# Other slots for the residual gather, the statistics, the quantised products and the splits of a transformer layer

## The edit

Items of a slot may now carry a fraction, which orders them within the slot over all tables; before, the tables stood one behind the other in each slot. The second half of the diagonal (`diag`, 1) is an item of its own behind `qrow` 1. The tables of the slots are new:

```diff
 def table(*rows):
-    items = {s: [] for s in range(SLOTS)}
-    for name, arg, s in rows:
-        items[s].append((name, arg))
-    return items
+    return sorted(((s, name, arg) for name, arg, s in rows), key=lambda row: row[0])
...
-H_ITEMS = table(("load", 0, 36), ("base", 0, 40))
-W_ITEMS = table(("wload", 0, 2), ("wabs", 0, 44), ("wsum", 0, 45), ("wsum", 1, 45),
-                ("tern", 0, 51), ("tern", 1, 53), ("wT", 0, 54), ("wT", 1, 55), ("wT", 2, 58), ("wT", 3, 59))
+H_ITEMS = table(("load", 0, 52), ("base", 0, 57))
+W_ITEMS = table(("wload", 0, 2), ("wabs", 0, 42), ("wsum", 0, 44), ("wsum", 1, 44.1),
+                ("tern", 0, 46.5), ("tern", 1, 53.5), ("wT", 0, 50), ("wT", 1, 54), ("wT", 2, 58), ("wT", 3, 60))
...
 R_ITEMS = preparation(xT=(0, 0, 1, 1), q=((2, 3), (4, 5), (6, 7), (16, 17)),
-                      k=((18, 19), (22, 23), 27, 27), v=(46, 46, (47, 48), (49, 50)),
-                      xsum=2, sq=(6, 18), sk=(24, 28), absq=20, diag=28, qrow=(29, 30), stat=(37, 41),
-                      fold=42, split=(44, 45, 52, 55), stage=52)
+                      k=((18, 19), 27, 27, 27), v=(48, 48, 48, (49, 50)),
+                      xsum=2, sq=(6, 17.5), sk=(27.1, 27.2), absq=18, diag=27.3, qrow=(22, 24), stat=(29, 30),
+                      fold=31, split=(34, 36.5, 51, 54), stage=50)
 F_ITEMS = feed_forwards(proj=(8, 9, 10, 11, 12, 13, 14, 15), rstd=16,
-                        xq=(17, 18, 20, 21, 26, 32, 36, 40), xqT=(19, 20, 21, 24, 31, 34, 38, 42),
-                        up=(20, 21, 24, 25, 33, 36, 40, 44),
-                        gelu=((range(0, 4), 26), (range(4, 8), 45)),
-                        gq=(28, 31, 34, 38, 47, 50, 53, 56), gT=(31, 34, 38, 42, 51, 54, 57, 60),
-                        down=(32, 35, 39, 43, 52, 55, 58, 61), store=62)
+                        xq=(17, 18, 20.5, 22, 26, 31.5, 39.5, 44.5),
+                        xqT=(17.9, 19.9, 20.9, 22.9, 35.9, 39.9, 43.9, 45.9),
+                        up=(20, 21, 23, 25, 36, 40, 44, 46),
+                        gelu=((range(0, 4), 26), (range(4, 8), 47)),
+                        gq=(29, 33, 36.6, 40.5, 50, 52, 54.5, 57), gT=(31, 34, 38, 42, 52, 55, 58, 61),
+                        down=(32, 35, 39, 43, 53, 56, 59, 62), store=63)
...
-R_FIRST = preparation(xT=(5, 5, 6, 6), q=((8, 9), (11, 12), (14, 15), (17, 18)),
-                      k=((20, 21), (23, 24), (26, 27), (29, 30)),
-                      v=((40, 41), (42, 43), (46, 47), (49, 50)),
-                      xsum=7, sq=(13, 19), sk=(25, 31), absq=22, diag=32, qrow=(33, 34), stat=(36, 37),
-                      fold=38, split=(39, 40, 46, 48), stage=50)
-F_LAST = feed_forwards(proj=(8, 9, 10, 11, 12, 13, 14, 15), rstd=16,
-                       xq=(17, 18, 20, 22, 26, 31, 34, 38), xqT=(18, 20, 22, 24, 30, 33, 36, 39),
-                       up=(20, 21, 23, 25, 31, 34, 37, 40), gelu=((range(0, 4), 26), (range(4, 8), 42)),
-                       gq=(28, 30, 33, 36, 44, 47, 50, 53), gT=(29, 32, 35, 38, 46, 49, 52, 55),
-                       down=(30, 33, 36, 39, 47, 50, 53, 56), store=57)
+R_FIRST = preparation(xT=(5, 5, 7, 7), q=((9, 11), (13, 15), (17, 19), (21, 23)),
+                      k=((25, 26), (28, 29), (31, 32), (34, 35)),
+                      v=((41, 43), (45, 46), (48, 49), (51, 52)),
+                      xsum=8, sq=(16, 24), sk=(30, 36), absq=24, diag=36.5, qrow=(27, 30), stat=(38, 39),
+                      fold=40, split=(42, 43, 50, 53), stage=51)
+F_LAST = feed_forwards(proj=(8, 9, 11, 12, 14, 15, 17, 18), rstd=19,
+                       xq=(20, 21, 23.5, 25.5, 30.5, 36, 40, 44), xqT=(21.9, 22.9, 24.9, 26.9, 36.9, 40.9, 44.9, 48.9),
+                       up=(23, 25, 27, 29, 37, 41, 45, 49), gelu=((range(0, 4), 30), (range(4, 8), 50)),
+                       gq=(32, 35, 38.5, 42.5, 52, 53.5, 55.5, 57), gT=(34, 38, 42, 46, 53, 55, 58, 60),
+                       down=(35, 39, 43, 47, 54, 56, 59, 61), store=62)
```

More of the change, by code:

```diff
@@ L66, in preparation @@
                  *halves("k", k), ("absq", 0, absq),
-                 *[("sk", i, sk[i]) for i in range(DT)], ("diag", 0, diag),
+                 *[("sk", i, sk[i]) for i in range(DT)], ("diag", 0, diag), ("diag", 1, diag),
                  ("qrow", 0, qrow[0]), ("qrow", 1, qrow[1]), ("stat", 0, stat[0]), ("stat", 1, stat[1]),
@@ L74, in feed_forwards @@
 def feed_forwards(proj, rstd, xq, xqT, up, gelu, gq, gT, down, store):
-    rows = [("rstd", 0, rstd)]
+    rows = [("rstd", 0, rstd), ("store", 0, store)] + [("gelu", tiles, s) for tiles, s in gelu]
     for t in range(NT):
@@ L79, in feed_forwards @@
                  ("xqT", t, xqT[t]), ("xq", t, xq[t]), ("proj", t, proj[t])]
[L80 to L83, removed]
+    return table(*rows)
 SPLITS = [("k", 0), ("q", 0), ("k", 1), ("q", 1)]
-H_ITEMS = table(("load", 0, 36), ("base", 0, 40))
-W_ITEMS = table(("wload", 0, 2), ("wabs", 0, 44), ("wsum", 0, 45), ("wsum", 1, 45),
-                ("tern", 0, 51), ("tern", 1, 53), ("wT", 0, 54), ("wT", 1, 55), ("wT", 2, 58), ("wT", 3, 59))
+H_ITEMS = table(("load", 0, 52), ("base", 0, 57))
+W_ITEMS = table(("wload", 0, 2), ("wabs", 0, 42), ("wsum", 0, 44), ("wsum", 1, 44.1),
+                ("tern", 0, 46.5), ("tern", 1, 53.5), ("wT", 0, 50), ("wT", 1, 54), ("wT", 2, 58), ("wT", 3, 60))
 W_NAMES = ("wload", "wabs", "wsum", "tern", "wT")
@@ L126 @@
                   ("sk", 1, 1), ("v", 0, 1), ("absq", 0, 1), ("diag", 0, 1), ("v", 1, 1), ("qrow", 0, 2), ("qrow", 1, 2),
+                  ("diag", 1, 2),
                   ("stat", 0, 2), ("stat", 1, 2), ("fold", 0, 2), ("v", 2, 2), ("v", 3, 2),
@@ L145, in plan @@
 def plan(*tables):
[L147 to L157, removed]
+    rows = sorted((row for t in tables for row in t), key=lambda row: row[0])
+    items, first, n = [[] for _ in range(SLOTS)], {}, 0
+    for s, name, arg in rows:
+        it = name, arg
+        if name in FIRST_HALF:
+            first[it] = n
+        if name in UNITS_OF:
+            assert first.get((name + "a", arg), n) == n
+            first[it] = n
+            n += UNITS_OF[name]
+        items[int(s)].append(it)
     return items, first, n
@@ L984, in prepare @@
                     step.wait()
-                    for c in range(4):
+                    if arg == 1:
+                        dve.wait_ge(unit_free, base + first[("qrow", 1)] + 1)
+                    for c in range(4 * arg, 4 * arg + 4):
                         last = V.tensor_scalar(diag[:, c, :], ident[:], stat[:, c:c + 1], None, ALU.mult)
@@ L991, in prepare @@
                         .then_inc(unit_free, 1)
[L992 to L997, removed]
                 elif name == "stat":
```

## The computation

```python
h = jnp.take(projection, x, axis=0)                    # token gather
n = layernorm(h)
q, k, v = n @ W_qkv + b_qkv                            # 16 heads
q_row_2 = max(sum(|q|, -1), -1) ** 2                   # the statistics, one of each per head
k_col_2 = max(sum(|k|, -2), -1) ** 2
denom = sqrt(sum(q * q)) * max(sum(|n|, -2), -1)
sim = -(q_row_2 - 2 * q @ k.T + k_col_2) / denom
h = h + (softmax(sim) @ v) @ W_proj + b_proj           # the same gather again, and its bias
n = layernorm(h)
g = gelu(bitlinear(n, W1, b1))                         # absmax per token, round to 8 bits, product
h = h + bitlinear(g, W2, b2)
```

## Baseline

| | before |
|---|---|
| median of three runs | 931.6 us |
| profiled execution | 927.41 us, its span 925.7 us |
| TensorE (PE) | 722.7 us busy, 78% |
| ScalarE (ACT) | 571.5 us, 62% |
| VectorE (DVE) | 485.7 us, 52% |
| GpSimd (POOL) | 167.4 us, 18% |
| chain that ended last | PE 46%, DVE 17%, ACT 14%, issue 5%, DMA 5%, POOL 4% |

### Profiler output for the unedited kernel

How to read it: one execution, slowest core, us unless ns; L and a number is a source line. 1 busy time by engine, 2 the same in 40 slices (tenths; PEclk the granted TensorE clock), 3 DMA queues, 4 the chain that set the end, 5 groups by cost and what they waited for, 6 DMA issues and landing times.

```text
span 925.7 us, 11807 instructions
## 1 busy us (share of the span) xinstructions
PE 722.7 (78%) x4308; PEld 265.3 (29%) x4308; DVE 485.7 (52%) x1091; ACT 571.5 (62%) x602; POOL 167.4 (18%) x156
## 2 busy tenths in 40 slices
PE   0750699999799989859999889589999777984464
PEld 0320222233233323223333223133242222323122
DVE  5684024355425767765343769637036374413895
ACT  0000578777687777656877687378878858780222
POOL 4320031052021200700011103500102034001110
PEclk9995699999899999979999999799999798997666
DMA  4106946085735341822870705336646045111001
GB/s 131 45 11 154 223 116 102 14 128 193 134 67 99 55 60 21 140 87 52 191 132 5 111 1 94 73 104 118 170 65 110 5 75 86 26 46 24 1 0 46
DMA packets 31874, 76.78 MB, mean 83 GB/s; under 512 B 12608, under 2 KB 14272, under 8 KB 31296
## 3 DMA queue, kind: packets, MB, share of 16 engines
q1 hardware_dynamic: 27648, 66.50, 36.2%
q0 software_dynamic: 3072, 8.39, 3.8%
q10 hardware_dynamic: 1088, 1.05, 0.4%
HBM read 49.69 MB, written 21.76 MB: 77 GB/s over the span
## 4 chain that ended last, share of the span: by engine, by line
PE 46%; DVE 17%; ACT 14%; issue 5%; DMA 5%; POOL 4%; SPq 2%; DVEq 0%; ACTq 0%; POOLq 0%
PE o_ps L511 17%; PE s_ps L561 13%; ACT probs L616 11%; PE m_ps L436 4%; PE m_ps L467 3%; PE m_ps L497 2%; DVE hid L1116 2%; ACT hid L602 2%; POOL h L774 2%; DVE sg L1074 2%; PE m_ps L445 2%; PE m_ps L482 1%; DMA parts_dram<-work 1%; DMA qh<-parts_dram 1%; DVE hid L1078 1%
## 5 line engine op out<-in xcount | busy, mean ns | idle before, releaser
L616 ACT ACTIVATE probs<-s_ps 128x1024 f32<-128x1024 f32 x512 | 492.4, 1026 | 231.0 <-PE s_ps L561 230.9
L511 PE MATMUL o_ps<-probs,vs 128*32 128x512 f32 x2048 | 280.8, 621 | 0.6 <-ACT probs L616 0.6
L561 PE MATMUL s_ps<-qh,kh 64*128 64x512 f32 x1024 | 212.8, 474 | 80.9 <-ACT probs L616 42.4
L561 PEld LDWEIGHTS s_ps<-qh,kh 64*128 64x128 f32 x1024 | 85.5, 190 | 242.6 <-ACT probs L616 186.0
L436 PE MATMUL m_ps<-xT,wqkv 128*128 128x512 f32 x128 | 66.7, 628 | 1.3 <-DVE xT L949 0.8
L511 PEld LDWEIGHTS o_ps<-probs,vs 128*32 128x32 f32 x2048 | 40.8, 109 | 86.9 <-issue 85.4
L960 DVE TENSOR_SCALAR qk<-m_ps,bqk 128x512 f32<-128x512 f32 x32 | 23.8, 749 | 75.0 <-PE m_ps L436 75.0
L822 POOL TENSOR_TENSOR h<-h,b_row 128x256 f32<-128x256 f32 x32 | 25.5, 796 | 193.0 <-DVE xq L1079 193.0
L497 PE MATMUL m_ps<-w2T,gqT 128*128 128x256 bf16 x256 | 37.8, 296 | 26.9 <-DVE gqT L1126 22.9
L602 ACT ACTIVATE hid<-hid 128x1024 f32<-128x1024 f32 x32 | 31.8, 1047 | 42.5 <-DVE hid L1116 42.5
L1116 DVE SCALAR_TENSOR_TENSOR hid<-m_ps,sx,b_row 128x512 f32<-128x512 f32 x64 | 45.2, 745 | 21.4 <-PE m_ps L482 21.3
(11 more groups left out here) (116 smaller groups left out, 667.7 us busy)
## 6 DMA issues: line engine op xcount, KB each, us to landing
parts_dram<-work SPq DMA_DIRECT2D x32, 512.0 KB
qh<-parts_dram SPq DMA_DIRECT2D x96, 128.0 KB
kh<-parts_dram SPq DMA_DIRECT2D x32, 256.0 KB
kh<-parts_dram SPq DMA_DIRECT2D x32, 128.0 KB
attn<-o_sb SPq DMA_DIRECT2D x64, 64.0 KB
a_div<-inv_dram SPq DMA_DIRECT2D x64, 64.0 KB, 2.3
out_h<-h SPq DMA_DIRECT2D x4, 1024.0 KB, 6.9
kh<-parts_dram SPq DMA_DIRECT2D x32, 112.0 KB
```

The lines of the kernel that those rows point to most:

```text
L511: last = nc.tensor.matmul(o_ps[32 * hh:32 * hh + 32, og % 2, :], vs[og // HALVES % 2][:, j, hh, :], probs[:, s % 2, hh, :], start=(j == 0) ...
L561: last = nc.tensor.matmul(s_ps[:, n % 2, a, :], kh[g % 2][r, p, j * P:(j + 1) * P], qh[g % 2][r, p, half * HALF:(half + 1) * HALF], start= ...
L616: nc.scalar.activation(probs[:, s % 2, 2 * p:2 * p + 2, :], s_ps[:, n % 2, :, :], ACT.Exp).then_inc(exp_done, 1)
```

## On the chip

New time over old: 1.0159, so slower.

The changed kernel takes 945.97 us (median of four runs, 943.99 to 947.62) beside 931.65 us before: a ratio of 1.0159, 95% interval 1.013 to 1.0188. It is slower by 1.6%; 897 us had been forecast. The profiled executions lie further apart than the medians (947.62 beside 927.41 us, spans 945.9 and 925.7 us), so stretches read from the two traces add up to 20 us, and medians to 14 us.

What follows compares the result with a forecast made beforehand. The prediction took in-order TensorE, over 90% busy in most stretches, as the bound, with its standstills to be won. Sum: 931.6 - 26 - 6 - 5 + 2 = 896.6 us; forecast 897 us, between 881 and 917.

Steps and rivals of the forecast that it cites:

- The gather stands in front of the statistics, and the change takes that wait away, 26 us.: Second and third round: gather queued ahead of the statistics' power on GpSimd; 10.8 us each plus clock, 26 us for both.
- Fold and splits meet four quantisations in slots 29 to 42, which may give back 2 us.: Slots 29 to 42: moved fold and splits meet four quantisations, a possible loss of 2 us.
- VectorE, 19 of 25 us busy, becomes the limit and each product waits 3 us more: 940 us.: Strongest opposing case, slots 27 to 44, both rounds: VectorE limits, products wait 3 us more, 940 us; slower had chance 0.05.
- The first round gives 6 us, behind the stores of the splits.: First round: a 9.3 us transfer of sums holds VectorE; moving the last two splits behind it gains about 6 us.
- In the fourth round TensorE waits for quantisations; a wider spacing gives 5 us.: Fourth round: TensorE, 18.6 of 25 us busy, waits for quantisations; wider spacing gains some 5 us.

## Looking back

### Why the prediction was wrong

The main cause of the slower time is the distance between a quantisation and its own transpose. In the rounds' tables xq is the quantisation of a tile on VectorE and xqT its transpose on TensorE, and the change put xqT of three of the first four tiles into the very slot of their xq. TensorE works in order, so three times in the second round, and likewise in the third, it stood still for some 3 us (2.88 to 3.26): for VectorE's seven operations of the quantisation (2.1 us) and what VectorE had to empty ahead of them. Slots 17 to 25, cut in the traces at the first exponential of a slot, went from 27.7 to 38.5 and 38.1 us, 21 us in all. With the slots of these tiles alone put back the kernel took 925.4 us in place of 946.0; with two quantisations moved earlier by a slot or so, and the first transpose moved later by one, it took 925.4 us as well. A second cause, the statistics and splits moved in front of the quantisations of the gelus, cost 20 us in slots 26 to 42 of the same rounds, of which putting them back gained 6.6 us.

Point by point:

- **"The gather stands in front of the statistics, and the change takes that wait away, 26 us."** Right in kind and nearly in size: slot 43, where the wait stood, fell from 14.6 and 14.5 us to 2.8 us twice, 23.7 us. With only the gather and its bias moved, the kernel took 913.2 us, ratio 0.9795, 19 us less than before: one line gains where the whole change loses 14 us. The wait was more than a place in GpSimd's queue, though. VectorE stood idle for 4.2 us until the power was done, and then the first operation of its fold took 5.07 us (0.23 us in the changed kernel) while GpSimd added the bias of the residual. The gather and this bias were always moved together, so the runs do not say what each is worth.
- **The step that failed: the sum had no term for the new slots of xq and xqT.** The prediction priced the gather, the statistics and the splits, and put these at nothing without a word. The new table shows them: xq 0 at 17 and xqT 0 at 17.9, xq 2 at 20.5 and xqT 2 at 20.9, xq 3 at 22 and xqT 3 at 22.9, where before at least one slot boundary, with 1.8 us or more of attention products, and mostly another item lay in between. Measured: 9.1 us of waits in each of the two rounds, and products at the lower clock behind five of the six; 21 us with both.
- **"Fold and splits meet four quantisations in slots 29 to 42, which may give back 2 us."** The mechanism was right and the size was not: in place of 2 us, slots 26 to 42 took 8.8 and 11.5 us more. The fold stands ahead of an eviction of gqT (TensorE waits 2.65 us), a split ahead of a quantisation (2.55 us). With reductions, fold and two splits put back the stretch was 49.6 and 50.0 us again, but slot 43 took 5.8 and 6.1 us, so the whole kernel gained only 6.6 us: 937.7 us. With this and the transposes put back it took 917.7 us, still more than with the gather alone moved (ratios 0.9869, 0.9846 to 0.9892, and 0.9795, 0.9756 to 0.9835): the rest of the new tables gains nothing, and where it loses is open.
- **"VectorE, 19 of 25 us busy, becomes the limit and each product waits 3 us more: 940 us."** This was the way named to the other side, and the time came out beyond it. But the larger part of the loss was not a busy VectorE: in slots 17 to 25 of the second round VectorE was busy for 17.8 of 38.5 us. It was the latency of one chain of short operations, with TensorE waiting at its end.
- **"The first round gives 6 us, behind the stores of the splits."** That wait is gone (slot 54 went from 7.1 to 2.7 us), but the sums of the weights now stand behind a split on VectorE: TensorE waits 1.8 us for them (1.0 before), the eight value products behind take 1.93 us, and slots 44 to 47 take 13.0 us (11.1 before). The round gained 1.3 us.
- **"In the fourth round TensorE waits for quantisations; a wider spacing gives 5 us."** The stretch was read wrongly: TensorE's longest wait there, 6.0 us, is for exponentials that stand behind four gelus on ScalarE, and a wider spacing of quantisations leaves that as it is. Slots 26 to 42 fell from 63.0 to 54.6 us, slots 48 to 63 grew from 35.4 to 44.4 us, as the second gelus and the products behind them moved into them. The round stayed at 174.3 us (174.2 before): the wait was moved, not taken away.

In sum, the second round took 8.0 us and the third 11.8 us more in the traces; the others changed little. Against the sum that is 2 us less from the gather, 10 us less from the first and fourth round, 18 us more for fold and splits, and 21 us for the term that was not there.

### What to carry to other kernels

When items are moved in a schedule that engines walk in order, list for every moved consumer the operations of its producer's chain, and leave at least that chain's time of other work between them on the consumer's engine: 2 to 3 us here, one slot. Price each part of a large change of tables by itself, for the part that is aimed at the largest wait can be right while another part pays for it. Compare traces by landmarks of the work, such as the first exponential of each slot, since a lag makes stretches of equal clock time compare different work.

### What the runs showed of the hardware

A wait of some 3 us on TensorE mostly cost more than itself. In the second round, behind the wait that ended at 315.46 the eight value products took 1.93 us and behind the one at 328.73 they took 1.91 us, beside 1.06 to 1.07 us elsewhere. The granted clock was 1.00 while TensorE waited and 0.50 under the first of these groups of products, which is the lower of its two levels, 1.2 in place of 2.4 GHz; over slots 17 to 25 it was 0.87, and 1.00 with the waits gone. But in the third round, behind a wait of 3.26 us that ended at 535.84, the same products took 1.07 us at a granted clock of 1.00. Rows of the changed kernel (us of PE, PEld, DVE, ACT and POOL, granted clock, DMA share, GB/s):

```profile
316.52:318.45 1.93, 1.93 (x11) 0.26 (x9) 1.79 (x8) 1.93 (x3) 0.51 (x1) 0.50 0.06 9
...
536.71:537.78 1.07, 1.07 (x11) 0.23 (x10) 0.00 (x0) 1.07 (x2) 0.00 (x0) 1.00 1.06 126
```

Over the second round's slots 17 to 25 TensorE stood still for 9.6 us beside 2.6 us before; that is 6.9 of the 10.7 us. The other 3.8 us are the slower products: it was busy for 28.90 us beside 25.10 us with nearly the same instructions (146 and 144). The Trainium skill, "TensorE: Matmul & The Clock Gate", section "HAM oscillation — how this bites in real kernels", describes the same pattern for waits on transfers: a wait lets the clock fall, and the products after it start slow. The waits of the second round agree, with VectorE as what was waited for; the one of 3.26 us in the third does not.

The first operation of the fold on VectorE, on 128 x 16 values, took 5.07 us in the kernel before and ended at 395.48, 0.04 us after GpSimd's addition of 128 x 2048 values; in the changed kernel, away from that addition, it took 0.23 us. In the third round before, another operation of the same size took 4.51 us and ended at 592.98, again 0.03 us after the addition. Not every operation of VectorE is held: a reduction beside such an addition in the fourth round, at 778.21, took its usual 1.22 us.

```profile
390.41 5.07 DVE L1038 TENSOR_SCALAR st<-st 128x16 f32<-128x16 f32 x1 [4.20 <-POOL st L796]
390.96 4.48 POOL L813 TENSOR_TENSOR h<-h,bp 128x2048 f32<-128x2048 f32 x1
```

A power of 128 x 16 values on GpSimd took 2.90 to 3.45 us in these traces, and the eight gathers of a round 10 to 12 us of its queue, so a small operation behind them is late by far more than its own length.
